# Row-maximum products as pairs of 64-row matmuls, with the preparation and loading of the attention operands rearranged

### What does this kernel compute?

```
# x: (2, 128, 32, 32).  Layer 0: attention over 1024 pixels, 8 heads of 16 channels
h = group_norm(x)
q, k, v = split(einsum('oc,bchw->bohw', qkv_w, h) + qkv_b)
attn = softmax(einsum('bhnd,bhmd->bhnm', q, k) * 16 ** -0.5)
x = x + proj_w @ einsum('bhnm,bhmd->bhnd', attn, v) + proj_b
# Layer 1: two deformable 3x3 convolutions, each with its offset convolution,
# bilinear sampling, group norm; then relu(out + x)
```

### What was edited?

- The matmul for the maxima uses 64 rows (products of the first two parts of each operand), in pairs: rows 0 to 63 with the first 512 keys, rows 64 to 127 with the other 512, from copies (`q_twin`, `k_twin`) that live in `flat`, `cur` and `wdc_sb`. The two of a pair write two PSUM banks.
- The rows of the parts are reordered through the weights' columns (`w_rows`), so that a stack is loaded by 3 or 4 transfers and not by 6. The twins take 4 more transfers for each group.
- ScalarE writes the first part straight from PSUM, and VectorE subtracts it from PSUM.
- The stacks of groups 2 and 3, the constants and the coefficients are issued after the first maxima have arrived (`max_in`), and the weights `w_dc` behind the last maxima.
- The loops over groups are written out. The bias row of the offset convolutions becomes a bfloat16 matmul.

```diff
-MAX_PACE = (4, 4, 4, 4, 4, 4, 4, 4)
+MAX_PACE = (2, 2, 2, 2, 2, 2, 2, 2)
...
-        q_parts = nc.dram_tensor("q_parts", (BATCH, 3, CH, PIX), BF16).ap()
-        k_parts = nc.dram_tensor("k_parts", (BATCH, 3, CH, PIX), BF16).ap()
+        q_rows = nc.dram_tensor("q_rows", (GROUPS, 3, CH // 2, PIX), BF16).ap()
+        k_rows = nc.dram_tensor("k_rows", (GROUPS, 3, CH // 2, PIX), BF16).ap()
+        qk_bias = nc.dram_tensor("qk_bias", (CH, 2), F32).ap()
...
+        w_rows = acc0[:, CH:3 * CH]
+        q_twin = (flat[:, :, :].rearrange("p b n -> p (b n)").bitcast(BF16),
+                  cur[:, :, :, :].rearrange("p b h w -> p (b h w)").bitcast(BF16))
+        k_twin = [wdc_sb[:, :, :].rearrange("p l n -> p (l n)").bitcast(BF16)[:, n * GROUP * HALF:(n + 1) * GROUP * HALF]
+                  for n in range(2)]
...
-        def stack_up(engine, b, op):
-            stack, dram, order = ((q_stack, q_parts, A_PARTS), (k_stack, k_parts, B_PARTS))[op]
-            def store(s):
-                engine.wait_ge(split_done[b][op], s + 1)
-                engine.dma_start(dram[b, s], parts[:, 2 * b + op, s, :]).then_inc(parts_out[b][op][s], STEP)
-            def load(g, s):
-                engine.wait_ge(parts_out[b][op][s], STEP)
-                h0 = g % 2 * GROUP
-                for slot in range(len(order)):
-                    if order[slot] == s:
-                        dst = stack[HD * slot:HD * (slot + 1), g * GROUP * PIX:(g + 1) * GROUP * PIX]
-                        engine.dma_start(dst.rearrange("d (h n) -> d h n", h=GROUP),
-                                         dram[b, s].rearrange("(h d) n -> d h n", h=HEADS)[:, h0:h0 + GROUP, :]
-                                         ).then_inc(stacks_in[op][g], STEP)
-            store(0)
-            store(1)
-            load(2 * b, 0)
-            store(2)
-            load(2 * b, 1)
-            load(2 * b, 2)
-            for s in range(3):
-                load(2 * b + 1, s)
...
+        def low_part(engine, b, op):
+            u = 2 * b + op
+            engine.wait_ge(mid_ready, u + 1)
+            engine.tensor_sub(parts[:, u, 2, :], left[b][:, op, :], parts[:, u, 1, :]).then_inc(low_ready[op], 1)
+        def store_rows(engine, g, op, part):
+            b = g // 2
+            u = 2 * b + op
+            if part == 0:
+                engine.wait_ge(high_ready, 2 * u + 2)
+            elif part == 1:
+                engine.wait_ge(mid_ready, u + 1)
+            else:
+                engine.wait_ge(low_ready[op], b + 1)
+            half = g % 2 * (CH // 2)
+            engine.dma_start((q_rows, k_rows)[op][g, part], parts[half:half + CH // 2, u, part, :]
+                             ).then_inc(rows_out[op][g][part], STEP)
+        def load_slots(engine, g, op, slots, copies, first, count):
+            rows = (q_rows, k_rows)[op][g, first:first + count].rearrange("s (d h) n -> (s d) (h n)", h=GROUP)
+            dst = (q_stack, k_stack)[op][HD * slots:HD * (slots + copies * count), g * GROUP * PIX:(g + 1) * GROUP * PIX]
+            if copies > 1:
+                rows = rows.unsqueeze(0).to_broadcast([copies, count * HD, GROUP * PIX])
+            engine.dma_start(dst, rows).then_inc(stacks_in[op][g], STEP)
+        def stack_up(engine, g, op):
+            def load(*args):
+                load_slots(engine, g, op, *args)
+            store_rows(engine, g, op, 0)
+            store_rows(engine, g, op, 1)
+            engine.wait_ge(rows_out[op][g][0], STEP)
+            if op == 0:
+                load(0, 2, 0, 1)
+                load(4, 1, 0, 1)
+                store_rows(engine, g, op, 2)
+                engine.wait_ge(rows_out[op][g][1], STEP)
+                load(2, 2, 1, 1)
+                engine.wait_ge(rows_out[op][g][2], STEP)
+                load(5, 1, 2, 1)
+            else:
+                load(5, 1, 0, 1)
+                store_rows(engine, g, op, 2)
+                engine.wait_ge(rows_out[op][g][1], STEP)
+                load(0, 2, 0, 2)
+                engine.wait_ge(rows_out[op][g][2], STEP)
+                load(4, 1, 2, 1)
+        def load_twins(engine, g):
+            for part in range(2):
+                engine.wait_ge(rows_out[0][g][part], STEP)
+                rows = q_rows[g, part].rearrange("(d h) n -> d (h n)", h=GROUP)
+                engine.dma_start(q_twin[g % 2][64 + 32 * part:96 + 32 * part, 0:GROUP * PIX],
+                                 rows.unsqueeze(0).to_broadcast([2, HD, GROUP * PIX])).then_inc(twins_in[g], STEP)
+            for part in range(2):
+                engine.wait_ge(rows_out[1][g][part], STEP)
+            rows = k_rows[g, 0:2].rearrange("s (d h) n -> (s d) h n", h=GROUP)[:, :, HALF:PIX]
+            for copy in range(2):
+                dst = k_twin[g % 2][64 + 32 * copy:96 + 32 * copy, :].rearrange("p (h n) -> p h n", h=GROUP)
+                engine.dma_start(dst, rows).then_inc(twins_in[g], STEP)
...
             stack_up(sp, 0, 0)
+            load_twins(sp, 0)
+            stack_up(sp, 1, 0)
+            load_twins(sp, 1)
...
-            step_rows(0, 0)
-            for g in range(1, GROUPS):
-                wait_stacks(sp, g)
-            with sp.Fori(0, GROUPS - 1) as g:
-                step_rows(g, 1)
-                step_rows(g + 1, 0)
-            step_rows(GROUPS - 1, 1)
+            for s in range(2 * GROUPS):
+                if s == 2:
+                    wait_stacks(sp, 2)
+                if s == 3:
+                    wait_stacks(sp, 3)
+                step_rows(s // 2, s % 2)
+                if s in (1, 3):
+                    sp.wait_ge(max_scores, (s + 1) * MAXT)
+                    load_twins(sp, s // 2 + 2)
+            sp.wait_ge(max_scores, 2 * GROUPS * MAXT)
+            wdc_slots = wdc_sb[:, :, :].rearrange("p l (k n) -> p l k n", k=TAPS)
+            wdc_taps = w_dc.rearrange("p l (k n) -> p l k n", k=TAPS)
+            sp.dma_start(wdc_slots[:, :, 1:TAPS, :], wdc_taps[:, :, 0:TAPS - 1, :]).then_inc(wdc_in, STEP)
+            sp.dma_start(wdc_slots[:, :, 0:1, :], wdc_taps[:, :, TAPS - 1:TAPS, :]).then_inc(wdc_in, STEP)
...
-            for op in (1, 0):
-                split(nc.gpsimd, 1, op, 1)
+            pool.wait_ge(prm_in, 2 * STEP)
+            for op in range(2):
+                cols = slice(op * CH, (op + 1) * CH)
+                nc.gpsimd.tensor_copy(w_rows[:, cols].rearrange("p (g d h) -> p g d h", g=2, d=HD),
+                                      wqk[:, cols].rearrange("p (g h d) -> p g d h", g=2, h=GROUP)).then_inc(w_ready, 1)
+            low_part(nc.gpsimd, 0, 0)
+            low_part(nc.gpsimd, 1, 0)
+            low_part(nc.gpsimd, 1, 1)
...
                 if g == 0:
-                    stack_up(pool, 1, 0)
-                    nc.gpsimd.memset(cur[:, :, :, :], 0.0).then_inc(border_set, 1)
+                    pool.wait_ge(max_in, STEP)
+                    for late in (2, 3):
+                        for op in range(2):
+                            stack_up(pool, late, op)
+                    pool.dma_start(cst_sb[:, 128:], cst[:, 128:]).then_inc(cst_in, STEP)
+                    pool.dma_start(woff_sb[:, :, :, :], w_off).then_inc(conv_in, STEP)
+                    for part in range(3):
+                        pool.dma_start(cbias_sb[3 * part:3 * part + 3, :], c_bias).then_inc(grid_in, STEP)
+                        pool.dma_start(grid_sb[3 * part:3 * part + 3, :], grid).then_inc(grid_in, STEP)
+                    pool.dma_start(coef_sb[:, :].bitcast(U16), coef).then_inc(coef_in, STEP)
...
+            pool.wait_ge(grid_in, 6 * STEP)
+            nc.gpsimd.tensor_copy(grid9[:, :], grid_sb[:, :]).then_inc(coefs_ready, 1)
+            is_part = place[0:9, 18:20]
+            for n in range(2):
+                link(nc.gpsimd.tensor_scalar(is_part[:, n:n + 1], neg_qx[0:9, :], -2.5 - 3 * n, None, ALU.is_lt))
+            link(nc.gpsimd.tensor_copy(bias_left[:, :], cbias_sb[:, :]))
+            for n in range(2):
+                link(nc.gpsimd.tensor_copy(bias_hi[:, :], bias_left[:, :]))
+                link(nc.gpsimd.tensor_scalar(bias_sub[:, :], bias_hi[:, :], is_part[:, n:n + 1], None, ALU.mult))
+                link(nc.gpsimd.tensor_tensor(bias_left[:, :], bias_left[:, :], bias_sub[:, :], ALU.subtract))
+            nc.gpsimd.tensor_copy(bias9[:, :], bias_left[:, :]).then_inc(coefs_ready, 1)
...
+            pool.wait_ge(max_scores, 2 * GROUPS * MAXT)
+            nc.gpsimd.memset(cur[:, :, :, :], 0.0).then_inc(border_set, 1)
...
-            act.wait_ge(x_in, BATCH * STEP)
-            wdc_slots = wdc_sb[:, :, :].rearrange("p l (k n) -> p l k n", k=TAPS)
-            wdc_taps = w_dc.rearrange("p l (k n) -> p l k n", k=TAPS)
-            act.dma_start(wdc_slots[:, :, 1:TAPS, :], wdc_taps[:, :, 0:TAPS - 1, :]).then_inc(conv_in, STEP)
-            act.dma_start(wdc_slots[:, :, 0:1, :], wdc_taps[:, :, TAPS - 1:TAPS, :]).then_inc(conv_in, STEP)
-            act.dma_start(woff_sb[:, :, :, :], w_off).then_inc(conv_in, STEP)
```

(173 more changed lines are left out.)

1 line of the change is left out of this document (added).

### What did one profiled run look like?

How to read it: one execution, slowest core, us unless ns; L and a number is a source line. 1 busy time by engine, 2 the same in 40 slices (tenths; PEclk the granted TensorE clock), 3 DMA queues, 4 the chain that set the end, 5 groups by cost and what they waited for, 6 DMA issues and landing times.

```text
span 531.7 us, 8838 instructions
## 1 busy us (share of the span) xinstructions
PE 449.0 (84%) x3046; PEld 189.7 (36%) x3046; DVE 347.3 (65%) x480; ACT 235.5 (44%) x455; POOL 48.9 (9%) x82
## 2 busy tenths in 40 slices
PE   0734838999999999999889776998999899988991
PEld 0320102222222222222122223555655565556771
DVE  6654955887788787886133666466857674767743
ACT  1400005666767766776733264128133812281211
POOL 4094400000000000021001022000010001000000
PEclk9985557999999999999999995999999989999996
DMA  8299970000000000000000000000000000000101
GB/s 289 73 182 190 179 96 1 2 1 2 0 1 0 1 0 1 0 1 2 1 1 0 2 0 1 1 2 1 1 1 2 1 1 1 1 2 2 41 1 44
DMA packets 8481, 15.04 MB, mean 28 GB/s; under 512 B 2763, under 2 KB 3083, under 8 KB 8446
## 3 DMA queue, kind: packets, MB, share of 16 engines
q10 hardware_dynamic: 3772, 7.32, 7.0%
q1 hardware_dynamic: 3762, 4.81, 3.8%
q0 software_dynamic: 912, 2.43, 2.5%
HBM read 10.23 MB, written 4.26 MB: 27 GB/s over the span
## 4 chain that ended last, share of the span: by engine, by line
PE 74%; DVE 10%; ACT 6%; DMA 6%; issue 3%; ACTq 0%; SPq 0%; DVEq 0%
PE ps L1253 14%; PE ps L1076 13%; PE ps L1087 11%; PE ps L1176 11%; PE ps L1068 9%; PE ps L1161 4%; DVE mx L724 4%; DMA k_parts<-arena 3%; ACT arena L598 2%; DMA max_rows<-mxT 2%; PE ps L1049 2%; PE ps L1184 2%; ACT arena L572 2%; PE ps L1142 2%; PE ps L1193 1%
## 5 line engine op out<-in xcount | busy, mean ns | idle before, releaser
L724 DVE TENSOR_REDUCE mx<-ps 128x1 f32<-128x1024 f32 x128 | 152.8, 1222 | 49.7 <-PE ps L1068 48.5
L572 ACT ACTIVATE arena<-ps 128x512 f32<-128x512 f32 x256 | 139.1, 595 | 82.8 <-PE ps L1076 80.8
L1068 PE MATMUL ps<-arena 96*128 (+1 forms) x256 | 104.6, 427 | 14.4 <-DMA arena<-k_parts 10.7
L1076 PE MATMUL ps<-arena 98*128 (+1 forms) x256 | 98.5, 392 | 19.7 <-DMA arena<-max_rows 9.0
L1253 PE MATMUL ps<-arena 128*128 128x140 f32 (+9 forms) x576 | 80.6, 295 | 6.7 <-DVE arena L909 6.7
L588 ACT COPY arena<-ps 128x512 f32<-128x512 f32 x32 | 18.7, 585 | 127.6 <-PE ps L1176 127.6
L1253 PEld LDWEIGHTS ps<-arena 128*128 128x128 f32 x576 | 69.9, 196 | 13.8 <-DVE arena L909 8.1
L1076 PEld LDWEIGHTS ps<-arena 98*128 (+1 forms) x256 | 24.1, 97 | 123.2 <-ACT arena L572 59.7
L1087 PE MATMUL ps<-arena 128*32 128x512 f32 x512 | 67.4, 604 | 0.0
L1176 PE MATMUL ps<-wdc_sb,flat 128*32 128x256 f32 x1024 | 64.2, 392 | 0.0
L1176 PEld LDWEIGHTS ps<-wdc_sb,flat 128*32 128x32 f32 x1024 | 30.7, 112 | 27.7 <-issue 11.0
(11 more groups left out here) (121 smaller groups left out, 303.0 us busy)
## 6 DMA issues: line engine op xcount, KB each, us to landing
arena<-k_parts ACTq DMA_DIRECT2D x24, 128.0 KB, 8.9
arena<-q_parts SPq DMA_DIRECT2D x12, 128.0 KB, 4.6
k_parts<-arena ACTq DMA_DIRECT2D x6, 256.0 KB, 7.8
arena<-q_parts POOLq DMA_DIRECT2D x12, 128.0 KB, 9.8
wdc_sb<-in_w_dc ACTq DMA_DIRECT2D x1, 1024.0 KB
q_parts<-arena SPq DMA_DIRECT2D x3, 256.0 KB, 2.1
q_parts<-arena POOLq DMA_DIRECT2D x3, 256.0 KB, 4.5
coef_sb<-in_coef ACTq DMA_DIRECT2D x1, 578.2 KB, 7.3
```

The costliest lines, as they stand in the source:

```text
L572: nc.scalar.activation(probs[:, u % PBUF, :], ps[:, u % 2, :], ACT.Exp, scale=float(HD) ** -0.5).then_inc(probs_ready, 1)
L724: nc.vector.reduce_max(mx[:, i:i + 1], ps[:, buf:buf + 2, :], AX.XY).then_inc(max_taken, 1)
L1068: last = nc.tensor.matmul(ps[:, 2 + 2 * (i % 2) + keys, :], q_stack[0:STACK, head_cols(g, j, qt * 128, 128)], k_stack[0:STACK, head_cols(g ...
L1076: nc.tensor.matmul(ps[:, u % 2, :], k_stack[0:STACK + 2, head_cols(g, j, kt * 128, 128)], q_stack[0:STACK + 2, head_cols(g, j, half * HALF ...
```

### What were the times without the change?

| | |
|---|---|
| time, median of 3 (lowest to highest) | 531.91 us (530.6 to 533.15) |
| the profiled execution: its time, its span | 533.47 us, 531.7 us |
| granted TensorE clock, mean | 0.927 |
| PE busy | 449.0 us (84%) |
| DVE busy | 347.3 us (65%) |
| ACT busy | 235.5 us (44%) |
| POOL busy | 48.9 us (9%) |

### What was predicted before the run?

The prediction took preparation of the attention to bound the kernel until about 82 us, then TensorE's work in the rounds. From 531.9 us, 15 (start) and 4 (rounds) off, 5 (late weights, crowded maxima) added: 518 us, range 498 to 534.

### Did it help?

New time over old: 1.0916, so slower.

The changed kernel takes 580.21 us (median of 4, 577.84 to 583.16), the kernel before 531.46 us beside it (median of 4). The ratio is 1.0916, with a 95% interval of 1.0857 to 1.0975: slower by 9.2%, where 518 us was forecast.

The account below looks back on a forecast made before the run.

Parts of the forecast that it names:

- The start: Before the attention: first stacks 5 to 7 us earlier and a faster transfer of maxima, worth about 15 us on the path.
- the small transfer of the maxima: In the start: the transfer of first maxima takes 2 to 4 us in place of 10.94.
- Crowded transfers of maxima in the first steps: In the attention's first steps: transfers of maxima crowded by others, counted as 1 us lost.
- The rounds: In the attention's 56 to 60 rounds: paired maximum matmuls less added tiling changes, net gain 0 to 8 us, counted 4.
- the saving of 0.42 us a round: In each attention round: two pairs running at once save 2 x 0.21 us of TensorE's work, 24 us over the stage.
- the 0.1 to 0.18 us counted: In each attention round: cost of each of three more tiling changes, together taking back 0.3 to 0.54 us.
- The late convolution weights: Before the last step: the weights' load starts after the last maxima, too close to that step, 4 us of waiting.

### Why was the prediction wrong?

**The main cause: loads with a repeated leading dimension of 2 got no more than two DMA engines' worth of time.** The forecast was 518 us, faster; the kernel took 580.21 us against 531.46. Two of q's loads, one of k's and both of q's twin, in each group, write two copies of the same rows from a source whose outermost dimension is a repeat of 2. Where they ran alone, the queues moved 51 GB/s with 12.7% of 16 engines' time with both queues at work (40 to 60 us), and 53 GB/s with 12.8% with one (91 to 97 us), where the kernel before had moved 166 to 193 GB/s between 20 and 60 us. With each of these transfers written as two plain ones, bytes and order the same, the kernel took 524.45 us, and that stretch ran at 137 GB/s. That is 56 us, more than the whole loss. The size of the pieces was not the reason: with 2 KB pieces in place of 8 KB they still ran at 50 GB/s (74 to 82 us), and the kernel took 570.72 us. The Trainium skill, DMA: Bandwidth & Descriptors, section "Rules for kernel authors", says that an outermost dimension of a size under 16, such as a leading zero-stride broadcast of c copies, confines the whole transfer to at most c engines. The trace agrees: two copies, and two engines' worth of 16. The Trainium skill, the same page, section "Why a DMA increments its semaphore by 16 and not by 1", says that on the queues of SyncE and ScalarE these are the lowest-numbered engines of the core; this fits that two queues together got no more than one.

**The start: 15 us gained was forecast, 24.1 us were lost.** The step that failed is that the first stacks would come 5 to 7 us earlier because the bulk and the later stacks no longer ran beside them, with the small transfer of the maxima down to 2 to 4 us. It took for granted that the new transfers would spread over the engines as those of before did. The first maximum matmul came at 63.2 us and not at 45.93, after a wait of 28.3 us for the twins. The small transfer of the maxima, forecast at 2 to 4 us, took 13.33 us; it had been issued behind the second group's twins, of whose four loads two have the repeat. With plain transfers the first exponential came at 67.3 us, against 81.8 before: 14.5 us gained, with the first maximum matmul at 40.58 us, 5.35 us earlier than before. So the reasoning on the order of the work and the size of its gain held once the transfers did spread.

**Crowded transfers of maxima in the first steps: 1 us was counted, some 12 us of waiting came.** The stacks of the last two groups, loaded at that time, have the same form, and the maxima of steps 1 and 2 took 11.60 and 11.51 us beside them; TensorE waited 6.5 and 5.5 us. The idle time also lowered the granted clock (0.80 from 100 to 140 us and 0.84 from 140 to 180, against 1.00 before), so that the first round of value products after a wait lasted 4.1 us and not 3.2. With plain transfers there was no such wait after the first exponential.

**The rounds: 4 us gained was forecast, some 3.5 us were lost.** That the pairs run at once was right (their matmuls start 0.01 us apart), and a change of tiling cost 0.1 us, the low end of the 0.1 to 0.18 us counted. The step that failed is the saving of 0.42 us a round, from which they were to be taken: the account added up TensorE's work and took a removed matmul as time saved. It was not. The round is a chain of scores, exponentials and value products. Three of the four maximum matmuls of before stood in TensorE's waits for ScalarE, and only the one between the fourth score and the value products was on the chain; a pair in its place costs as much, and a change of tiling more (0.64 us for that stretch, against 0.54 with full-height matmuls). With the maxima made by full-height matmuls again, the slow transfers kept, rounds went from 3.21 to 3.10 us and the kernel was 3.5 us faster. With both pairs moved behind the second score, rounds were 2.89 us and the kernel was 13.2 us faster. The Trainium skill, TensorEngine Tiling (Array Packing), section "Key Properties", says that a change of tiling mode drains TensorE. The trace agrees in kind: from the fourth score to a pair it is 0.32 us, to a full-height matmul 0.23 us.

**The late convolution weights: 4 us of waiting was forecast, 2.4 us came,** in front of the last step. That term was right in kind. The last two steps together took 65.7 us and not 60.8, so about as much again was lost there beside the wait.

With the loads as plain transfers the kernel took 524.45 us, still over the 518 us of the forecast: the rounds cost time where 4 us of gain was counted, and the part behind the attention, for which nothing was counted, was 1.9 us longer in the profiled execution. What made it longer stays open.

### What carries over to other kernels?

Look at the outermost dimension of a transfer's source before counting its bytes. A repeat of 2 in front held a load to two of 16 DMA engines' worth here, and two plain transfers in its place made the kernel 56 us faster. A mean share of DMA engines near 12.5% while everything waits, with two queues no faster than one, is the sign of it. And before a matmul's time is counted as saved, find where in the round it stands: four matmuls in place of two pairs changed a round by 0.1 us, and the move of one pair out of the chain changed it by 0.3 us.

### What did the runs show of the hardware?

- A transfer of another form suffers beside the crowded ones, though the mean share of the 16 engines is 12.7 to 12.8%: stores of 128 KB landed after 19.46 and 26.75 us, and the maxima (4 transfers of 2 KB) after 11.5 to 13.3 us, with 8 KB pieces under way. With 2 KB pieces the maxima took 8.2 and 8.5 us. With plain transfers, the store of the first maxima was waited for 1.0 us. That their shares on the two crowded engines are what they waited for fits this, and wasn't tried by itself.
- Two 64-row matmuls of 512 columns on the two halves of TensorE's rows, to two PSUM banks, started 0.01 us apart and took 0.39 us each, as long as one of 98 rows. Two such pairs in a row started 0.23 us apart.
